# Moving the normalised tokens of a first stage into the image's buffer, with spread scatters and a store in four pieces

## The chip, the cores and the metric

The kernel runs on one core of one Trainium2 chip. The metric is the device time of one execution in microseconds, the median of three runs. Engines are named as in the profile: TensorE (PE), VectorE (DVE), ScalarE (ACT), GpSimd (POOL) and SyncE (SP), which here only issues DMAs.

## What is computed

Two blocks in a row on 8 images of 128 channels and 64 x 64 pixels. The change lies in the first half of the first block, the involution and the routing of its tokens to eight experts. Cut to that, with `_ln_c` a normalisation over channels of each pixel and `_ln_t` one over the channels of a token:

```python
x = x + _L0_conv_ref(_ln_c(x), ...)      # involution: 7x7 kernels made from each pixel
t = _to_tokens(x)                        # (8, 4096, 128)
t = t + _L0_ffn_ref(_ln_t(t), ...)       # switch FFN: one of 8 experts per token
# inside _L0_conv_ref
t = relu(bn(einsum('bchw,oc->bohw', x, w1) + b1))
wt = (einsum('bchw,oc->bohw', t, w2) + b2).reshape(B, G, K * K, H, W)
for i in range(K):
    for j in range(K):
        s = s + wt[:, :, i * K + j][:, :, None] * xg[:, :, :, i:i + H, j:j + W]
out = s * wt.sum(axis=2)[:, :, None]
# inside _L0_ffn_ref
idx = argmax(softmax(x @ gate_w + gate_b))
pos = running count of the tokens of the same expert, kept = pos < C
buf = zeros((E, C, D)).at[idx, pos].set(x, mode='drop')
```

After it come the experts, a 3x3 convolution block with a graph attention over 524288 edges, a second expert layer, and the output. The change touches none of these.

## The kernel before

The kernel is one program of several stages, each a block of its own in which every engine has its own list of instructions and engines wait for each other by semaphores. The first stage, `involution_and_routing`, takes the 8 images one after the other (`B`); the stage after it reads what the first has scattered to `xb`. VectorE also sorts the graph's edges in this stage, an eighth of the steps in each image (`starts`, `compare_step`).

An image is cut into 13 x 13 patches of 5 x 5 pixels (`PR` rows of `PR` patches, `NP` in all). For one image `i` the work is:

1. *Normalised image* `xp`: TensorE centres strips of the raw image `xr` (`centre_strips`), ScalarE squares them, VectorE takes the reciprocal and multiplies (`norm`). This is done for image `i + 1` inside image `i`.
2. *Hidden maps and taps*: TensorE (L383, L399), copied out of PSUM by ScalarE and VectorE (L519, L660).
3. *Patch rows*: GpSimd copies the rows of patches out of `xp` (`patches`, L309) into two alternating buffers that lie in `xr`; row `a` waits until the transposes of row `a - 2` are done. TensorE transposes four patches at a time (L411), ScalarE copies them (L485), TensorE multiplies them by the taps (L431) into two alternating PSUM banks, and ScalarE copies the sums (`sums`, L496) into `so`. There are 39 such sums (`NS`), three to a row.
4. *Scaling and residual*: when all sums are there and the image is in `xs` (`loaded`), VectorE multiplies `so` (L688) and adds it to the image in `xs` (L682, eight strips, counted by `x1_ready`). SyncE stores `xs` to `x1` (L269).
5. *Tokens*: TensorE multiplies the tiles of `xs` by a centring matrix with the gate's columns (L455), 32 tiles in 11 groups (`NG`) of three, in three PSUM banks used in turn. ScalarE copies a group to `ht` and squares it (L540, L543, counted by `tok_act`); VectorE takes the gate's logits and sums the squares (L700, L701, counted by `tok_dve`). TensorE's group `q` waits for both counts of group `q - 3`.
6. *Routing*: VectorE normalises `ht`, finds expert and slot of each token, and writes the 32 columns of slots `sidx` (L650, `slots_ready`).
7. *Scatter*: GpSimd issues 32 indirect DMAs (L318), each with 128 tokens from `ht` to `xb`, waits until they have landed, and counts `ht_free`. This happens inside image `i + 1`, after its patch rows 0 and 1 and before its row 2; that of the last image after the loop.

`ht` is a view of `so`: the tokens of image `i` lie where the sums of image `i + 1` are to go. So ScalarE waits for `ht_free` before its first sum of each image but the first:

```python
ht = so[:].rearrange("p a b -> p (a b)")[:, 0:TILES * TW].rearrange("p (t c) -> p t c", c=TW)
...
                        if i and not free:
                            act.wait_ge(ht_free, i)
                            free = True
                        sums(i, n)
```

SyncE's list for image `i` is: wait until all patches are transposed, load the raw image `i + 1` into `xr`; fill an eighth of `yb` with zeros; wait for all eight `x1_ready`, store `x1`; wait for the last token group and for the store, load image `i + 1` into `xs`. A token in `xb` has 129 values (`TW`): 128 channels and its number.

Of the kernel before, what the change touches and what calls it, by code (L numbers as in the profile page):

```python
# [10 lines left out]
ACT = mybir.ActivationFunctionType  # L11
AX = mybir.AxisListType
F32 = mybir.dt.float32
# [3 lines left out]
P = 128  # L17
B, H, W = 8, 64, 64
HW = H * W
M = B * HW  # L20
TILES = HW // P
NT = 512
LT = HW // NT
# [7 lines left out]
PR = -(-H // OUT)  # L31
# [82 lines left out]
TW = P + 1  # L114
# [3 lines left out]
def involution_and_routing(nc, scattered, x, x1, xb, yb, keep, edges, keys, sign, pick, ident, w):  # L118
# [3 lines left out]
    with ExitStack() as ctx:  # L122
        sb = lambda n, s, d: ctx.enter_context(nc.sbuf_tensor(f"a_{n}", s, d))
# [8 lines left out]
        TG = 3  # L132
        NG = -(-TILES // TG)
        CW = P + E0
        xs = sb("xs", [P, HW], F32)
        xr = sb("xr", [P, HW], F32)
        xp = sb("xp", [P, PI, PI], F32)
        hid = sb("hid", [P, OUT, OUT, NP], F32)
        taps = sb("taps", [P, NP, G * NOUT], F32)
        so = sb("so", [P, PO, PO], F32)  # L140
        ht = so[:].rearrange("p a b -> p (a b)")[:, 0:TILES * TW].rearrange("p (t c) -> p t c", c=TW)

        xq = [xr[:, z * PR * KIN:(z + 1) * PR * KIN] for z in range(2)]
        shared = sb("shared", [P, 3 * 4 * P], F32)
# [20 lines left out]
        square = shared[:, TILES * E0:TILES * E0 + 3 * TG * P].rearrange("p (u t c) -> p u t c", u=3, c=P)  # L165
# [11 lines left out]
        raw_loaded, loaded = sem("raw_loaded"), sem("loaded")  # L177
# [4 lines left out]
        zeroed, rows_zeroed, blank = sem("zeroed"), sem("rows_zeroed"), sem("blank")  # L182
# [17 lines left out]
        x1_ready = sem("x1_ready")  # L200
        x1_stored = sem("x1_stored")
        tok_psum = sem("tok_psum")
        tok_act = sem("tok_act")
# [7 lines left out]
        slots_ready = sem("slots_ready")  # L211
        ht_free = sem("ht_free")

        NB3 = -(-G * NOUT // 3)
        NX4 = -(-NP // 4)
        cols = [(0, 5), (5, 10), (10, 13)]
# [22 lines left out]
        rows_of = lambda a: a.rearrange("p (r w) -> p r w", w=W)  # L239
# [6 lines left out]
        @block.sync  # L246
        def _(sp):
            sp.dma_start(xr[:], x[0]).then_inc(raw_loaded, 16)
            for dst, src in ((w1t[:], w["w1t"]), (w2t[0:CR].rearrange("k g t -> k (g t)"), w["w2t"]),
                             (w2t[CR:CR + 1].rearrange("k g t -> k (g t)"), w["b2"]),  # L250
                             (bn[:, 0:5], w["bn"]), (gw[:], w["gate_w"]),
                             (gb[:], w["gate_b"].broadcast_to([P, E0]))):
                sp.dma_start(dst, src).then_inc(consts, 16)
            sp.dma_start(xs[:], x[0]).then_inc(loaded, 16)
            xbz = xb.rearrange("(q p r) d -> q p (r d)", q=8, p=P).rearrange("q p (r d) -> q p r d", d=2 * TW)
            ybz = yb.rearrange("(q p r) d -> q p (r d)", q=B, p=P).rearrange("q p (r d) -> q p r d", d=2 * P)
            sp.wait_ge(blank, 1)
            for q in range(8):
                sp.dma_start(xbz[q], blanks[:].unsqueeze(1).broadcast_to([P, SLOTS // (16 * P), 2 * TW])
                             ).then_inc(zeroed, 16)  # L260

            for i in range(B):
                if i + 1 < B:
                    sp.wait_ge(patch_psum, NX4 * (i + 1))
                    sp.dma_start(xr[:], x[i + 1]).then_inc(raw_loaded, 16)
                sp.dma_start(ybz[i], blanks[:, 0:2 * P].unsqueeze(1).broadcast_to([P, M // (2 * B * P), 2 * P])
                             ).then_inc(rows_zeroed, 16)
                sp.wait_ge(x1_ready, LT * (i + 1))
                sp.dma_start(x1[i], xs[:]).then_inc(x1_stored, 16)  # L269
                if i + 1 < B:  # L270
                    sp.wait_ge(tok_psum, NG * (i + 1))
                    sp.wait_ge(x1_stored, 16 * (i + 1))
                    sp.dma_start(xs[:], x[i + 1]).then_inc(loaded, 16)
            sp.wait_ge(x1_stored, 16 * B)
            sp.wait_ge(rows_zeroed, 16 * B)

        @block.gpsimd
        def _(pool):
            nc.gpsimd.memset(blanks[:], 0.0).then_inc(blank, 1)
            nc.gpsimd.memset(centre[:, 0:P], -1.0 / P).then_inc(setup, 1)  # L280
            nc.gpsimd.memset(pick[:], 0.0).then_inc(setup, 1)
            nc.gpsimd.memset(xp[:], 0.0).then_inc(setup, 1)
            nc.gpsimd.iota(part[:], pattern=[[0, 1]], base=0, channel_multiplier=1).then_inc(part_made, 1)
            nc.gpsimd.memset(onesb[:], 1.0).then_inc(setup, 1)
            nc.gpsimd.memset(upper[:], 1.0).then_inc(setup, 1)
            nc.gpsimd.memset(eps6[:], 1e-6).then_inc(setup, 1)
            nc.gpsimd.memset(eps5[:], 1e-5).then_inc(setup, 1)
            nc.gpsimd.iota(em8[:], pattern=[[1, E0]], base=-E0, channel_multiplier=0,
                           allow_small_or_imprecise_dtypes=True).then_inc(setup, 1)
            nc.gpsimd.iota(number[:], pattern=[[P, TILES]], base=-NOWHERE, channel_multiplier=1,  # L290
                           allow_small_or_imprecise_dtypes=True).then_inc(setup, 1)
            pool.wait_ge(setup, 9)

            nc.gpsimd.affine_select(out=centre[:, 0:P], in_=centre[:, 0:P], compare_op=ALU.not_equal,
                                    fill=1.0 - 1.0 / P, base=0, pattern=[[-1, P]],
                                    channel_multiplier=1).then_inc(setup, 1)
            nc.gpsimd.affine_select(out=pick[:], in_=pick[:], compare_op=ALU.not_equal, fill=1.0 / P, base=0,
                                    pattern=[[1, LT], [-1, LT]], channel_multiplier=0).then_inc(setup, 1)
            nc.gpsimd.affine_select(out=upper[:], in_=upper[:], compare_op=ALU.is_gt, fill=0.0, base=0,
                                    pattern=[[1, P]], channel_multiplier=-1).then_inc(setup, 1)  # L300
            pool.wait_ge(setup_v, 4)
            nc.gpsimd.memset(taps[:].rearrange("p a b -> p (a b)"), 0.0).then_inc(setup, 1)
            pool.wait_ge(setup, 13)

            def patches(i, a):
                if a >= 2:
                    pool.wait_ge(patch_psum, NX4 * i + (PR * (a - 1) - 1) // 4 + 1)
                rows = xp[:, OUT * a:OUT * a + IN]
                nc.gpsimd.tensor_copy(  # L309
                    xq[a % 2].rearrange("p (b r c) -> p b r c", r=IN, c=IN),  # L310
                    bass.AP(tensor=rows.tensor, offset=rows.offset,
                            ap=[list(rows.ap[0]), [OUT, PR], [PI, IN], [1, IN]])).then_inc(patch_rows, 1)

            def scatter(i):
                pool.wait_ge(slots_ready, i + 1)
                pool.wait_ge(zeroed, 128)
                for t in range(TILES):
                    nc.gpsimd.indirect_dma_start(  # L318
                        xb, bass.IndirectOffsetOnAxis(ap=sidx[:, t:t + 1], axis=0), ht[:, t], None,
                        bounds_check=SLOTS - 1, oob_is_err=False).then_inc(scattered, 16)  # L320
                pool.wait_ge(scattered, 16 * TILES * (i + 1))
                pool.sem_inc(ht_free, 1)

            for i in range(B):
                pool.wait_ge(normed, LT * (i + 1))
                for a in range(PR):
                    if a == 2 and i:
                        scatter(i - 1)
                    patches(i, a)
            scatter(B - 1)  # L330

        @block.tensor
        def _(pe):
# [129 lines left out]
        def _(act):  # L463
# [42 lines left out]
            for i in range(B):  # L506
# [15 lines left out]

                if i:
                    act.wait_ge(slots_ready, i)
                free = False
                for kind, n in order:
                    if kind == "patch":
                        patches(i, n)
                    else:
                        if i and not free:  # L530
                            act.wait_ge(ht_free, i)
                            free = True
                        sums(i, n)
                if i + 1 < B:
                    centred_strips(i + 1)
# [1 line left out]
                for q in range(NG):  # L537
                    act.wait_ge(tok_psum, NG * i + q + 1)
                    n = tiles_of(q)
                    nc.scalar.activation(ht[:, TG * q:TG * q + n, 0:P], group(q)[:, :, 0:P], ACT.Copy)  # L540
                    if q >= 3:
                        act.wait_ge(tok_dve, NG * i + q - 2)
                    nc.scalar.activation(square[:, q % 3, 0:n], group(q)[:, :, 0:P], ACT.Square).then_inc(tok_act, 1)  # L543
                act.wait_ge(tok_dve, NG * (i + 1))
                nc.scalar.activation(dev[:], se[:], ACT.Sqrt, bias=eps5[:], scale=1.0 / P).then_inc(tok_dev, 1)
            exp(B - 1)
# [2 lines left out]
        def _(dve):  # L549
# [106 lines left out]
            for i in range(B):  # L656
# [17 lines left out]

                dve.wait_ge(sum_act, NS * i + NS)
                dve.wait_ge(loaded, 16 * (i + 1))
                xv = rows_of(xs[:])

                def add(t):
                    dve.wait_ge(scaled, PR * i + (8 * t + 7) // OUT + 1)  # L680
# [1761 lines left out]
```

## Time and profile before

| | us |
|---|---|
| median of three runs | 8130.51 |
| lowest and highest run | 8129.3, 8148.41 |
| the profiled execution | 8119.96 |
| its span, first to last instruction | 8118.2 |

The profile is of one execution. Its page gives the busy time of each engine over the span: TensorE 7127.6 us (88%), VectorE 5290.3, GpSimd 5031.3, ScalarE 2133.9. These are sums over stages with different limits; for a change in one stage, the reader needs the stretch of that stage, and in it, for each engine, what it did in order of time and what ended each idle time. A row of the time order gives the start, the time taken, the engine, the line, the operation with output and inputs, the count of instructions merged in it, and in brackets the idle time before it and who released it. "POOLq L322" is the GpSimd sequencer's count `ht_free`.

### The profile page before, as it was taken

Reading aid. Unit: us, or ns where it says so; the run is one execution under the profiler, and the core shown is the slowest. Engines: PE = TensorE matmul, PEld = TensorE weight load, DVE = VectorE, ACT = ScalarE, POOL = GpSimd, SP = SyncE. Lnnn points to the kernel's source line nnn. Section 1 sums busy time; section 2 is a strip of 40 time slices with the busy share of each in tenths; the row PEclk is TensorE's granted clock in tenths of the full one; section 3 lists DMA queues with packets and bytes.
Section 4 is the critical chain, followed back from the end, with each engine's and each line's share of the span. In section 5 each row is a group of like instructions: output and inputs, shape, how many; then the busy total and the mean of one; then the engine's idle time right before and its main releaser. Section 6 shows DMA issues by size and latency. Waiting matters only on the chain. (4 is left out here: it accounts for less than half of the span.)

```text
span 8118.2 us, 97223 instructions
## 1 busy us (share of the span) xinstructions
PE 7127.6 (88%) x34853; PEld 5237.2 (65%) x34853; DVE 5290.3 (65%) x7812; ACT 2133.9 (26%) x4196; POOL 5031.3 (62%) x4822
## 2 busy tenths in 40 slices
PE   8887888699959999489999999999999999999668
PEld 5666666466624444267777777777777777777457
DVE  6666656477765443167777777777777677777588
ACT  5555665344412121011111111111111111111110
POOL 2343333577735553477777777777777777777473
PEclk9998999799979999799999999999999999999889
DMA  7111111222133343551111211111111121111257
GB/s 188 55 59 53 49 49 69 83 59 58 41 100 88 86 71 46 58 62 42 42 42 41 50 45 42 42 42 42 42 42 41 44 50 42 42 42 42 80 190 271
DMA packets 464347, 533.44 MB, mean 66 GB/s; under 512 B 243520, under 2 KB 386302, under 8 KB 441346
## 3 DMA queue, kind: packets, MB, share of 16 engines
q1 hardware_dynamic: 295202, 327.93, 15.2%
q0 software_dynamic: 149632, 72.60, 7.0%
q10 hardware_dynamic: 19296, 130.03, 4.0%
q8 instruction: 134, 2.20, 0.1%
q14 instruction: 83, 0.68, 0.0%
HBM read 263.12 MB, written 278.84 MB: 67 GB/s over the span
## 5 line engine op out<-in xcount | busy, mean ns | idle before, releaser
L1870 POOL DMA_INDIRECT e_row<-rows_dram,e_idx x3328 | 3164.3, 951 | 1022.5 <-issue 1013.9
L1765 PE MATMUL e_found<-e_pieces,e_hot 128*128 128x512 f32 x12288 | 3043.8, 400 | 0.0
L1765 PEld LDWEIGHTS e_found<-e_pieces,e_hot 128*128 128x128 f32 x12288 | 2245.7, 188 | 498.4
L1902 DVE TENSOR_TENSOR e_hot<-e_spread,e_lows 128x1024 fp32r<-128x1024 f32 x770 | 935.2, 1215 | 300.5 <-PE e_spread L1751 293.9
L1927 DVE TENSOR_TENSOR e_prod<-e_found,e_pick 128x512 f32<-128x512 f32 x768 | 530.2, 690 | 799.8 <-PE e_found L1765 794.4
L1835 ACT ACTIVATE e_ex<-e_dx 128x512 f32<-128x512 f32 x64 | 38.5, 601 | 2936.2 <-DVEq L1963 2936.2
L1932 DVE TENSOR_REDUCE e_row<-e_prod 128x16 f32<-128x512 f32 x768 | 785.3, 1023 | 0.0
L1778 PE MATMUL e_bank<-e_h,e_w 128*128 128x512 f32 x1024 | 521.0, 634 | 176.4 <-ACT e_hid L1825 176.4
L799 POOL DMA_INDIRECT yb_dram<-b_y,b_home x320 | 547.6, 1711 | 206.8 <-issue 103.9
L309 POOL COPY a_xr<-a_xp 128x1573 f32<-128x1573 f32 x104 | 208.4, 2009 | 701.3 <-DVE a_xp L593 404.6
L1787 PEld LDWEIGHTS e_bank<-e_w,e_hid 128*128 128x128 f32 x4096 | 498.7, 195 | 101.0 <-issue 101.0
L431 PE MATMUL a_bank<-a_taps,a_shared 128*128 128x100 f32 x2704 | 393.2, 285 | 162.7 <-ACT a_so L496 153.0
L1306 PE MATMUL c_conv<-c_xp,c_w 128*128 128x512 f32 x1152 | 517.3, 603 | 0.0
L1787 PE MATMUL e_bank<-e_w,e_hid 128*128 128x128 f32 x4096 | 496.8, 278 | 0.0
L1154 POOL DMA_INDIRECT v_dram<-c_ad,keep_first_i x256 | 257.7, 1007 | 356.5 <-ACT c_ad L1379 159.4
L431 PEld LDWEIGHTS a_bank<-a_taps,a_shared 128*128 128x128 f32 x2704 | 347.9, 197 | 195.8 <-ACT a_so L496 178.3
L318 POOL DMA_INDIRECT xb_dram<-a_so,a_sidx x256 | 300.9, 1175 | 237.7 <-DVE a_sidx L650 156.5
L1778 PEld LDWEIGHTS e_bank<-e_h,e_w 128*128 128x128 f32 x1024 | 188.5, 200 | 368.9 <-ACT e_hid L1825 252.1
L1751 PEld LDWEIGHTS e_spread<-keep_ident,e_code 128*128 128x128 f32 x1540 | 285.9, 189 | 184.4 <-DMA e_att<-in_conv_att_src 109.2
L1751 PE MATMUL e_spread<-keep_ident,e_code 128*128 128x128 f32 x1540 | 296.8, 274 | 119.5 <-DMA e_att<-in_conv_att_src 109.1
L1306 PEld LDWEIGHTS c_conv<-c_xp,c_w 128*128 128x128 f32 x1152 | 215.9, 192 | 280.1 <-issue 279.2
L1476 DVE TENSOR_TENSOR c_xs<-c_xs,c_rl 128x512 f32<-128x512 f32 x64 | 44.4, 694 | 532.2 <-ACT c_rl L1336 531.9
(393 smaller groups left out, 10008.2 us busy)
## 6 DMA issues: line engine op xcount, KB each, us to landing
ys_dram<-e_y ACTq DMA_DIRECT2D x64, 1024.0 KB, 3.9
f_ye<-ys_dram SPq DMA_DIRECT2D x64, 1024.0 KB, 6.2
e_row<-rows_dram,e_idx POOLq DMA_INDIRECT x3328
res_dram<-e_st ACTq DMA_DIRECT2D x64, 768.0 KB
xb_dram<-a_blanks SPq DMA_DIRECT2D x8, 2580.0 KB
b_tok<-xb_dram SPq DMA_DIRECT2D x80, 258.0 KB, 2.8
a_xr<-in_x SPq DMA_DIRECT2D x8, 2048.0 KB, 9.3
a_xs<-in_x SPq DMA_DIRECT2D x8, 2048.0 KB, 8.2
```

What stands on the lines that cost most here:

```text
L318: nc.gpsimd.indirect_dma_start(xb, bass.IndirectOffsetOnAxis(ap=sidx[:, t:t + 1], axis=0), ht[:, t], None, bounds_check=SLOTS - 1, oob_is_ ...
L431: mm = nc.tensor.matmul(bank[6 + v % 2][:, (b - b0) * G * NOUT:(b - b0 + 1) * G * NOUT], xt[:, u % 3, z % 4, :], taps[:, z, :], start=True ...
L799: nc.gpsimd.indirect_dma_start(yb, bass.IndirectOffsetOnAxis(ap=home[:, n % 4, k:k + 1], axis=0), y[:, n % 2, k], None, bounds_check=M - 1 ...
L1306: mm = nc.tensor.matmul(convb[n % 2][:], w9[:, k], xp[:, i % 2, 8 * s + a:8 * s + a + 8, b:b + W], start=(k == 0), stop=(k == K3 * K3 - 1))
L1751: nc.tensor.matmul(spread[:], code[:, s, j:j + 1].broadcast_to([P, P]), ident[:], start=True, stop=True).then_inc(code_spread, 1)
L1765: mm = nc.tensor.matmul(found[k % 2][:].rearrange("p s c -> p (s c)"), hot[:, k % 2, g], pieces[:, q, g].rearrange("p s c -> p (s c)"), st ...
L1778: nc.tensor.matmul(bank[m % UPB][:], w1[:, e, f * P:(f + 1) * P], h[:, s], start=True, stop=True).then_inc(up_psum, 1)
L1787: mm = nc.tensor.matmul(bank[UPB + n % DNB][:, t], hid[:, n % 2, f, t], w2[:, n % NE, f], start=(f == 0), stop=(f == NF1 - 1))
L1870: nc.gpsimd.indirect_dma_start(row[:, s, u], None, rows, bass.IndirectOffsetOnAxis(ap=idx[:, s, u:u + 1], axis=0)).then_inc(gath[s], 16)
L1902: nc.vector.tensor_tensor(hot[:, k % 2], spread[:].unsqueeze(1).broadcast_to([P, HG, P]), lows[:].unsqueeze(2).broadcast_to([P, HG, P]), A ...
L1927: nc.vector.tensor_tensor(prod[:, k % 2], found[k % 2][:], pick[:, j].unsqueeze(2).broadcast_to([P, HS, HF]), ALU.mult).then_inc(masked, 1)
L1932: nc.vector.tensor_reduce(row[:, s, UP + j, 0:HF], prod[:, k % 2].rearrange("p s c -> p c s"), AX.X, ALU.add).then_inc(picked, 1)
```

## The change

`ht` moves from `so` to the buffer of the image: `xs` becomes the first 4096 columns of a buffer `xall` of 32 x 129 columns, and `ht` is a view of all of `xall`. From that follow:

- ScalarE's wait for `ht_free` before its sums goes.
- A token group is written over columns of the image, shifted by one column per tile. So ScalarE's copy of group `q` waits until TensorE has read group `q + 1`, and that of group 0 until the whole image has been stored to `x1`. ScalarE now squares first and copies second, and `tok_act` is counted by the copy.
- The store to `x1` is cut into four pieces, each issued when two more strips are added; it counts 64.
- The load of the next image into `xs` waits for `ht_free`, that is until the scatters of this image have landed.
- GpSimd's scatters are spread: 22 of them (`AHEAD`) follow patch row 1, one more follows each later row until all 32 are out, and the wait for their landing stands after the last row.

```diff
-        xs = sb("xs", [P, HW], F32)
+        xall = sb("xs", [P, TILES * TW], F32)
+        xs = xall[:, 0:HW]
...
-        ht = so[:].rearrange("p a b -> p (a b)")[:, 0:TILES * TW].rearrange("p (t c) -> p t c", c=TW)
+        ht = xall[:].rearrange("p (t c) -> p t c", c=TW)
...
+        AHEAD = 22
...
-                sp.wait_ge(x1_ready, LT * (i + 1))
-                sp.dma_start(x1[i], xs[:]).then_inc(x1_stored, 16)
+                for q in range(4):
+                    sp.wait_ge(x1_ready, LT * i + 2 * (q + 1))
+                    c = slice(2 * q * NT, 2 * (q + 1) * NT)
+                    sp.dma_start(x1[i][:, c], xs[:, c]).then_inc(x1_stored, 16)
                 if i + 1 < B:
-                    sp.wait_ge(tok_psum, NG * (i + 1))
-                    sp.wait_ge(x1_stored, 16 * (i + 1))
-                    sp.dma_start(xs[:], x[i + 1]).then_inc(loaded, 16)
-            sp.wait_ge(x1_stored, 16 * B)
+                    sp.wait_ge(ht_free, i + 1)
+                    sp.dma_start(xs, x[i + 1]).then_inc(loaded, 16)
+            sp.wait_ge(x1_stored, 64 * B)
...
             for i in range(B):
                 pool.wait_ge(normed, LT * (i + 1))
+                sent = 0
                 for a in range(PR):
-                    if a == 2 and i:
-                        scatter(i - 1)
                     patches(i, a)
-            scatter(B - 1)
+                    if a and i:
+                        if a == 1:
+                            pool.wait_ge(slots_ready, i)
+                            pool.wait_ge(zeroed, 128)
+                        upto = TILES if a == PR - 1 else min(TILES, AHEAD + a - 1)
+                        scatter(i - 1, sent, upto)
+                        sent = upto
+                if i:
+                    scatter_ended(i - 1)
+            pool.wait_ge(slots_ready, B)
+            scatter(B - 1, 0, TILES)
+            scatter_ended(B - 1)
...
-                        if i and not free:
-                            act.wait_ge(ht_free, i)
-                            free = True
                         sums(i, n)
...
-                    nc.scalar.activation(ht[:, TG * q:TG * q + n, 0:P], group(q)[:, :, 0:P], ACT.Copy)
                     if q >= 3:
                         act.wait_ge(tok_dve, NG * i + q - 2)
-                    nc.scalar.activation(square[:, q % 3, 0:n], group(q)[:, :, 0:P], ACT.Square).then_inc(tok_act, 1)
+                    nc.scalar.activation(square[:, q % 3, 0:n], group(q)[:, :, 0:P], ACT.Square)
+                    act.wait_ge(tok_psum, NG * i + min(q + 2, NG))
+                    if q == 0:
+                        act.wait_ge(x1_stored, 64 * (i + 1))
+                    nc.scalar.activation(ht[:, TG * q:TG * q + n, 0:P], group(q)[:, :, 0:P], ACT.Copy).then_inc(tok_act, 1)
```

`scatter(i, first, last)` now issues the scatters of the tiles `first` to `last - 1`, and `scatter_ended(i)` holds the wait for their landing and the count of `ht_free`.

## Rows read from the trace of the kernel before

**Rows 1.** The page's first line: span and instructions.

```profile
span 8118.2 us, 97223 instructions
```

**Rows 2.** Busy time by window (then clock, DMA share, GB/s): the stage's middle.

```profile
200.00:1440.00 1240.00, 991.72 (x6070) 780.48 (x6068) 758.02 (x1011) 708.52 (x1889) 445.70 (x317) 0.92 0.16 55
```

**Rows 3.** Groups by line, first stage: busy, mean ns, idle before, releasers.

```profile
L496 ACT COPY a_so<-a_bank 32x125 f32<-32x125 f32 (+1 forms) x1248 | 313.8, 251 | 150.4 <-POOLq L322 137.1 <-PE a_bank L431 0.8
```

**Rows 4.** ScalarE in order of time: start, us, instruction, idle before it.

```profile
622.38 1.11 ACT L496 COPY a_so<-a_bank 32x125 f32<-32x125 f32 x4 [19.20 <-POOLq L322]
...
625.65 0.60 ACT L485 ACTIVATE a_shared<-a_bank 121x512 f32<-121x512 f32 x1 [0.53 <-PE a_bank L411]
...
628.20 0.60 ACT L485 ACTIVATE a_shared<-a_bank 121x512 f32<-121x512 f32 x1 [1.14 <-PE a_bank L411]
```

**Rows 5.** TensorE by window: busy, granted clock, DMA share, GB/s.

```profile
626.00:628.00 2.00, 2.00 (x11) 0.50 0.00 0
...
630.00:632.00 2.00, 1.82 (x17) 1.00 0.00 0
```

**Rows 6.** GpSimd in order of time, the same image.

```profile
573.34 0.98 POOL L318 DMA_INDIRECT xb_dram<-a_so,a_sidx  x1 [15.35 <-DVE a_sidx L650]
...
600.23 1.89 POOL L318 DMA_INDIRECT xb_dram<-a_so,a_sidx  x1 [0.30 <-issue]
...
602.42 1.97 POOL L318 DMA_INDIRECT xb_dram<-a_so,a_sidx  x1 [0.30 <-issue]
...
629.88 2.11 POOL L309 COPY a_xr<-a_xp 128x1573 f32<-128x1573 f32 x1 [5.07 <-PE a_bank L411]
...
654.39 1.75 POOL L309 COPY a_xr<-a_xp 128x1573 f32<-128x1573 f32 x1 [1.90 <-PE a_bank L411]
...
674.48 1.57 POOL L309 COPY a_xr<-a_xp 128x1573 f32<-128x1573 f32 x1 [2.88 <-PE a_bank L411]
```

**Rows 7.** GpSimd, last image: its longest scatter and its longest patch copy.

```profile
1309.68 2.91 POOL L318 DMA_INDIRECT xb_dram<-a_so,a_sidx  x1 [0.30 <-issue]
...
1349.71 3.69 POOL L309 COPY a_xr<-a_xp 128x1573 f32<-128x1573 f32 x1 [2.21 <-PE a_bank L411]
```

**Rows 8.** VectorE, the same image: end of its sorting, start of its scaling.

```profile
650.98 2.59 DVE L74 TENSOR_TENSOR keys<-keys 128x1024 f32<-128x1024 f32 x1
...
653.50 1.21 DVE L75 TENSOR_TENSOR keys<-keys 128x1024 f32<-128x1024 f32 x1
...
687.92 1.30 DVE L688 TENSOR_TENSOR a_so<-a_so,a_bank 128x325 f32<-128x325 f32 x3 [33.21 <-ACT a_so L496]
```

**Rows 9.** The token strips of one image on three engines.

```profile
711.17 2.35 PE L455 MATMUL a_bank<-a_centre,a_xs 128*128 128x136 f32 x18
...
712.23 0.49 ACT L540 ACTIVATE a_so<-a_bank 128x384 f32<-128x384 f32 x1
...
717.12 0.49 ACT L540 ACTIVATE a_so<-a_bank 128x384 f32<-128x384 f32 x1 [2.49 <-PE a_bank L455]
...
718.03 0.18 DVE L700 COPY a_shared<-a_bank 128x24 f32<-128x24 f32 x1 [0.92 <-ACT a_shared L543]
...
718.13 0.54 DVE L701 TENSOR_REDUCE a_se<-a_shared 128x3 f32<-128x384 f32 x1
...
724.13 0.39 ACT L540 ACTIVATE a_so<-a_bank 128x256 f32<-128x256 f32 x1
```

**Rows 10.** DMA issues by line: KB each, median us to landing.

```profile
a_xs<-in_x SPq DMA_DIRECT2D x8, 2048.0 KB, 8.2
...
x_dram<-a_xs SPq DMA_DIRECT2D x8, 2048.0 KB, 7.0
```

**Rows 11.** DMA issues on SyncE's queue, and ScalarE in the last image.

```profile
698.09 0.33 SPq L269 DMA_DIRECT2D x_dram<-a_xs  x1
...
1409.06 0.33 SPq L269 DMA_DIRECT2D x_dram<-a_xs  x1
...
1409.07 0.49 ACT L540 ACTIVATE a_so<-a_bank 128x384 f32<-128x384 f32 x1 [10.21 <-DVE a_xs L682]
```

More of the change, by code:

```diff
@@ L253, in _ @@
                 sp.dma_start(dst, src).then_inc(consts, 16)
-            sp.dma_start(xs[:], x[0]).then_inc(loaded, 16)
+            sp.dma_start(xs, x[0]).then_inc(loaded, 16)
             xbz = xb.rearrange("(q p r) d -> q p (r d)", q=8, p=P).rearrange("q p (r d) -> q p r d", d=2 * TW)
@@ L312, in patches, with scatter @@
                             ap=[list(rows.ap[0]), [OUT, PR], [PI, IN], [1, IN]])).then_inc(patch_rows, 1)
[L314 to L317, printed above, removed]
+            def scatter(i, first, last):
+                for t in range(first, last):
                     nc.gpsimd.indirect_dma_start(
@@ L320, in scatter, with scatter_ended @@
                         bounds_check=SLOTS - 1, oob_is_err=False).then_inc(scattered, 16)
+            def scatter_ended(i):
                 pool.wait_ge(scattered, 16 * TILES * (i + 1))
@@ L524, in _ @@
                     act.wait_ge(slots_ready, i)
-                free = False
                 for kind, n in order:
@@ L676, in _ @@
                 dve.wait_ge(loaded, 16 * (i + 1))
-                xv = rows_of(xs[:])
+                xv = rows_of(xs)
                 def add(t):
```

## The prediction

> **What bounds the kernel now.** I read the page's first line for the span [rows 1], then a table of windows over the first stage, then the groups by line, and at last one image engine by engine. The profiled execution took 8119.96 us, 1.76 us more than its span; the median of the three plain runs is 8130.51, so 10.5 us above it. I make the sum against the profiled execution and then shift it by these 10.5 us.
>
> The change touches only the first stage, about the first 1480 us. In its middle no engine is full: TensorE is busy 992 us of 1240, VectorE 758, ScalarE 709, GpSimd 446 [rows 2]. So images hand work from engine to engine, and what counts is which wait ends last. The reader should look at the copy of the patch sums into `so` (L496): ScalarE sat idle 137.1 us before it, all of it released by GpSimd's count `ht_free` (L322), in the seven images that have a predecessor [rows 3]. In one image the wait is 19.20 us [rows 4]. It is no spare time: TensorE has two PSUM banks for the sums, fills both, and then waits for ScalarE to empty one; VectorE finished sorting at 654.7 and sat idle 33.21 us for the last sum [rows 8]. All three engines thus wait for 32 scatters, issued in one piece from 573.34 on, 1.28 us apart ((600.23 - 573.34) / 21) and later up to 2.27 us apart [rows 6].
>
> **The wait that goes.** Tokens leave `so`, so the sums need no `ht_free`. ScalarE was ready at 622.38 - 19.20 = 603.18 [rows 4]; TensorE had the first sum done, since it fills two banks before it stops. Hence minus 137.1 us over seven images. What is late next is ScalarE itself: from its first sum at 622.38 to VectorE's start at 687.92 [rows 4, 8] it takes 65.5 us for 13 rows of patches, and four rows take 20.09 us (654.39 to 674.48 [rows 6]), 5.02 a row. This pace is unchanged.
>
> **The clock behind the wait.** After the pause TensorE ran with a granted clock of 0.50, its lower level of 1.2 GHz, and was back at 1.00 by 630 [rows 5]. In this time ScalarE waited for it 0.53 and 1.14 us [rows 4]. Without the pause the clock stays up, as I take it: 1.67 x 7 = 11.7 us more. Bounds: nothing, or half of the five slow microseconds, 2.5 x 7 = 17.5.
>
> **Scatters behind the patch rows.** GpSimd now copies rows 0 and 1, issues 22 scatters, then one scatter after each row. The 22nd is the one at 600.23, done at 602.1 [rows 6]; the copy of row 2 (2.11 us for its like) then ends near 604.3, while TensorE still has most of the 26 patches of rows 0 and 1 ahead of it. Later rows: GpSimd waits at least 1.90 us before a copy [rows 6], and a scatter with its issue takes 0.30 + 0.98 to 0.30 + 1.97 us. At worst it is 0.4 us late, against a buffer of one row (5.02 us) that TensorE works on meanwhile. I cost it at nothing. Beside the longer sorting steps of the last image a scatter took 2.91 and a copy 3.69 us [rows 7]; a row that pairs usual values from there (3.0 + 2.3) is 0.3 us too slow, which gives the bound 0.3 x 11 rows x 7 = 23 us.
>
> On this point a page speaks. Trace: the scatter takes 0.98 us, and 1.89 to 1.97 once VectorE sorts [rows 6]. The Trainium skill, SBUF — State Buffer, section "Who interferes with whom", calls the port pair of VectorE and GpSimd an exclusive lock, and infers that a `tensor_tensor` does not hold up descriptor generation. By that inference the moved scatters would cost 1.28 us each, and GpSimd could never set the pace; the rows differ, so the measurement decides, and the rival below keeps its chance.
>
> **The token strips.** ScalarE now squares first, waits for TensorE's next group, and copies into the image's buffer; only then is VectorE released. Queued behind that wait is all of ScalarE's token work, and VectorE's sums and the next normalisation wait for it. Before, a PSUM bank came round every three groups: seven groups took 717.12 to 724.13, 1.00 us each [rows 9], so a turn took 3.0 us, of which TensorE's group is 0.78 (2.35 / 3), ScalarE's two passes 0.98, VectorE 0.64 (718.03 to 718.67), and 0.6 are left for handovers. Now the copy of group q needs TensorE's group q+1, which needs VectorE's sum of group q-2: the square falls out of the turn, but only two groups share it, (3.0 - 0.49) / 2 = 1.26 a group. Eight groups at 0.26 more, and the last copy behind its square with 0.39, make 2.5 us an image, 20 for eight. Bounds: 0.5 x 8 = 4, if only the reversed passes count; or, with TensorE at its lower clock throughout (0.78 becomes 1.56, the turn 3.29), 0.64 x 8 groups + 0.39 = 5.5 an image, 44 in all.
>
> **The store in four pieces.** The first copy of an image waits for all of `x1` to land. The store is issued at 698.09 and lands 7.0 us later [rows 10, 11], 705.1; ScalarE gets to the tokens at 712.23 [rows 9]. The centring of the next image hides it with 7 us to spare, and three of the pieces leave earlier still. Should this cover go, it costs up to 7.0 us an image. In the last image it is gone: no centring stands between, and store and first copy start together (1409.06 and 1409.07 [rows 11]). There I take 4 us between 0 and 7.0, since only the last quarter leaves that late. Three more issues of 0.33 us on SyncE cost nothing; it is waiting anyway.
>
> **The image's load.** It now waits for all scatters of the image to land, so it leaves after GpSimd's last patch copy instead of before routing. On that copy's clock: end 676.05 [rows 6], plus 8.2 us [rows 10] is 684.3, and VectorE needs it at 687.92 [rows 8]. All three shift together; 3.6 us remain, less a few tenths of handover. Behind it on SyncE's queue stands the load of the raw image, which waits for the last patches and is issued about when this one has landed. Cost nothing; each microsecond beyond the slack costs 7.
>
> **VectorE's sorting** had 33.2 us of slack, and 33.2 - 20.9 = 12.3 remain. A sorting step takes 1.21 us, and 2.59 beside a patch copy [rows 8]; four more copies now meet it, 5.5 us, still covered.
>
> **The sum.** -137.1 - 11.7 + 20 + 4 = -124.8 us. From 8119.96 that is 7995.2; beside the median 8130.51 it is 8005.7. I predict 8006.
>
> **Rivals.**
> - *Token strips at the lower clock.* TensorE pauses more often there, as 2.49 us before one copy show [rows 9]. Then 44 in place of 20: 8030. Against it: the clock did come back in the longer phases around.
> - *The sort becomes the bound.* If each of the 10 remaining scatters stretched a sorting step as a copy does, 14 x 1.38 = 19.3 us against 12.3 of slack: 7.0 x 7 = 49 us, 8055. Against it: of the rows only the step beside a copy is long.
> - *GpSimd sets the pace: slower.* Its place is each row from 2 on: copy, issue, scatter, issue. From 6.64 us a row (5.02 + 124.8 / 77) the gain is gone, from 6.96 the kernel is slower by more than 0.3%. At the longest pieces of the last image, 3.69 + 0.30 + 2.91 + 0.30 = 7.2 [rows 7], it costs 2.18 x 77 = 168 against the gain of 124.8: 8174. For it: scatters and copies both lengthen beside the sort. Against it: usual pairs need 4.0 to 5.3 us.
> - *The wait changes its name only.* The new wait for `x1` or for the image's load takes the place of the old one; that needs 18 us late in each image, beyond both slacks, and the time stays near 8130. The rows give the two transfers 7.0 and 8.2 us, so this is unlikely.
>
> **Chances.** Forecast 0.70; lower clock in the strips 0.12; sort 0.10; GpSimd's pace 0.04; the wait renamed 0.04. A measurement of this kernel can tell 0.3%, 24 us, from no change. So faster 0.92, within 0.3% 0.04, slower 0.04. Range: all unknowns at their cheap ends give -137.1 - 17.5 + 4 = -150.6, 7980, and 10 us less if the run falls as the profiled one did: 7970. The dear side reaches past the first two rivals: 8060. This leaves out the last two, 0.08, and some of the edges.
>
> **What would show it.** Right: no idle time of ScalarE before L496 put down to GpSimd, the slots of successive images ready some 19 us closer together, granted clock 1.00 through the sums, ScalarE's first token copy without a wait for the store except in the last image, VectorE still waiting for ScalarE before L688. Wrong: idle TensorE transposes waiting for GpSimd's copies (pace), VectorE waiting for the image's load, or token strips more than 5 us longer.

## The result

The changed kernel takes 7996.85 us (median of four runs, 7975.67 to 8014.46) against 8132.24 for the kernel before beside it: ratio 0.983, interval 0.9814 to 0.9846, 135 us less. In a second session it took 7996.96 against 8126.39, ratio 0.9837 (0.9824 to 0.9851). The forecast was 8006, a gain of 124.8; 8006 lies between the lowest and the highest run. The profiled execution's span fell from 8118.2 to 7989.7 us, by 128.5.

From the groups by line of the first stage after (busy us, mean ns, idle time before, its releasers): the sums' copy, ScalarE's copy of the transposed patches, the sums and the transposes on TensorE, and the scaling:

```profile
L509 ACT COPY a_so<-a_bank 32x125 f32<-32x125 f32 (+1 forms) x1248 | 314.5, 252 | 13.4 <-PE a_bank L444 0.7
...
L498 ACT ACTIVATE a_shared<-a_bank 121x512 f32<-121x512 f32 (+1 forms) x344 | 200.3, 590 | 41.1 <-PE a_bank L424 35.0
...
L444 PE MATMUL a_bank<-a_taps,a_shared 128*128 128x100 f32 x2704 | 382.5, 279 | 27.9 <-ACT a_so L509 17.8 <-ACT a_shared L498 7.1
...
L424 PE MATMUL a_bank<-keep_ident,a_xr 128*121 128x128 f32 x1352 | 210.1, 278 | 7.8 <-POOL a_xr L312 7.8
...
L700 DVE TENSOR_TENSOR a_so<-a_so,a_bank 128x325 f32<-128x325 f32 x104 | 46.6, 487 | 54.7 <-ACT a_so L509 54.7
```

Before the sums' copy stood 150.4 us of idle time, 137.1 of it released by GpSimd's count [rows 3]; now 13.4, none of it GpSimd's. TensorE's wait for that copy (L444) is 17.8 us in all. VectorE still waits for the last sum, 54.7 us in all, where one wait alone was 33.21 [rows 8].

From the time order of both traces the stage splits so, summed over the images. A token strip is counted here from ScalarE's first pass over a token group to its square root behind the last group. Slots of the last image are ready at 1434.96 before and 1307.29 after, 127.7 us earlier, so what follows the first stage takes the same time in both but for 0.9 us. The last column has the prediction's terms; that of the sums is its term for the clock.

```
us                                            before    after   change   predicted
slots ready to first sum, 7 images             355.1    220.1   -134.9     -137.1
first to last sum, 7 images                    458.0    451.6     -6.4      -11.7
   of these, images 1 to 6                     393.3    382.6    -10.7
   of these, the last image                     64.7     69.0     +4.3
token strips, 8 images                         100.2    116.2    +16.0      +24
```

The three lines add up to -125.3 us; the missing 2.4 lie in the routing and in the first image.

TensorE's windows in the sums of image 3, counted from 0 (busy, granted clock, DMA share, GB/s), and GpSimd in the same image, with the issue of the image's load on SyncE's queue:

```profile
566.00:568.00 2.00, 2.00 (x18) 1.00 0.00 0
...
574.00:576.00 2.00, 2.00 (x21) 1.00 0.00 0
```

```profile
562.76 0.98 POOL L319 DMA_INDIRECT xb_dram<-a_xs,a_sidx  x1 [0.30 <-issue]
567.07 2.14 POOL L312 COPY a_xr<-a_xp 128x1573 f32<-128x1573 f32 x1 [3.33 <-PE a_bank L424]
569.37 1.78 POOL L319 DMA_INDIRECT xb_dram<-a_xs,a_sidx  x1 [0.16 <-issue]
...
587.22 2.52 POOL L312 COPY a_xr<-a_xp 128x1573 f32<-128x1573 f32 x1 [2.70 <-PE a_bank L424]
...
596.46 1.70 POOL L312 COPY a_xr<-a_xp 128x1573 f32<-128x1573 f32 x1
...
616.47 2.20 POOL L312 COPY a_xr<-a_xp 128x1573 f32<-128x1573 f32 x1 [0.63 <-PE a_bank L424]
...
617.24 0.33 SPq L276 DMA_DIRECT2D a_xs<-in_x  x1
```

The clock is 1.00 where it was 0.50 at the start of the sums [rows 5]. After the 22nd scatter GpSimd waits 3.33 us for TensorE before it may copy row 2; later copies wait between nothing, at 596.46, and 2.70 us, at 587.22, where at least 1.90 had been idle before [rows 6].

### The profile page after: what moved, and what is told of

Its sections match the earlier page's. It is cut to its first block and busy times, and to the rows that moved or that the text cites. A ratio compares the mean times of both kernels' runs of the same rounds, so it can differ in the third digit from the quotient of the medians.

```text
span 7989.7 us, 97304 instructions
## 1 busy us (share of the span) xinstructions
PE 7120.7 (89%) x34853; PEld 5221.1 (65%) x34853; DVE 5327.8 (67%) x7812; ACT 2136.4 (27%) x4196; POOL 5064.7 (63%) x4822
## 5 line engine op out<-in xcount | busy, mean ns | idle before, releaser
L319 POOL DMA_INDIRECT xb_dram<-a_xs,a_sidx x256 | 319.0, 1246 | 232.1 <-DVE a_sidx L662 161.1
L444 PE MATMUL a_bank<-a_taps,a_shared 128*128 128x100 f32 x2704 | 382.5, 279 | 27.9 <-ACT a_so L509 17.8
L1176 POOL DMA_INDIRECT keys<-dsts_dram,keep_last_i x256 | 261.4, 1021 | 213.3 <-DVE c_frst L1460 97.5
```

What stands on the lines that cost most here:

```text
L319: nc.gpsimd.indirect_dma_start(xb, bass.IndirectOffsetOnAxis(ap=sidx[:, t:t + 1], axis=0), ht[:, t], None, bounds_check=SLOTS - 1, oob_is_ ...
L444: mm = nc.tensor.matmul(bank[6 + v % 2][:, (b - b0) * G * NOUT:(b - b0 + 1) * G * NOUT], xt[:, u % 3, z % 4, :], taps[:, z, :], start=True ...
```

## The experiments

**Do the two parts count alone?** `all_scatters_after_row1` keeps the move and takes the spreading away, `ahead_27` half of it.

```diff
-        AHEAD = 22
+        AHEAD = 32
```

In `ahead_27` the number is 27.

> The changed kernel with AHEAD = 32: all scatters of an image stand after patch row 1 again, as in the kernel before; the tokens stay in the image's buffer and ScalarE has no wait for them. It separates the move of the tokens from the spreading of the scatters. Theory (both parts count: without the wait, GpSimd's queue is what would come late next): the copy of patch row 2 starts behind 32 scatters instead of 22, some 16 us later than in the changed kernel (10 scatters at 1.28 to 2.27 us); TensorE and ScalarE have work for some 5 us of that, so each of seven images loses 10 to 12 us: 8065 to 8085, sums of an image 74 to 76 us instead of 63.7, and TensorE's transposes wait for GpSimd's copies. Rival A (the move alone brings it, the spreading is decoration): 7997, sums still 63.7. Rival B (the spreading alone brings it): near 8132.

> The changed kernel with AHEAD = 27, between 22 and 32. Theory: the copy of row 2 starts about 7 us later than with 22, of which some 5 are slack: sums of 64 to 67 us instead of 63.7, 1 to 3 us an image, 8000 to 8020. Rival (the loss grows with each scatter ahead of row 2, no slack): half of what AHEAD = 32 loses.

Measured: 8112.68 us, ratio 0.9976 (0.9963 to 0.9989), and 8061.39 (one run). Both lie above what I expected. With 32 the sums of an image take 78.8 to 86.7 us, with 27 they take 70.5 in five images and 74.0 and 78.0 in two, instead of 63.7. GpSimd's copy of row 2 and TensorE's wait behind it, first with all 32 scatters ahead, then with 27:

```profile
615.64 1.69 POOL L312 COPY a_xr<-a_xp 128x1573 f32<-128x1573 f32 x1
...
617.48 1.18 PE L424 MATMUL a_bank<-keep_ident,a_xr 128*121 128x128 f32 x4 [14.58 <-POOL a_xr L312]
```

```profile
587.04 1.70 POOL L312 COPY a_xr<-a_xp 128x1573 f32<-128x1573 f32 x1
...
588.89 1.18 PE L424 MATMUL a_bank<-keep_ident,a_xr 128*121 128x128 f32 x4 [5.21 <-POOL a_xr L312]
```

The first scatters of these images start at 568.25 and 549.13, so row 2 is copied 47.4 and 37.9 us after them, against 31.3 with 22 (535.81 to 567.07): 16.1 and 6.7 us later, and the sums of these images take 16.7 and 6.8 us longer. The loss is the delay, nearly one for one. The 5 us of slack that I expected do not exist: the only slack is the 3.33 us that GpSimd waits with 22. And without the spreading the move is worth 0.24%: TensorE's wait for the patches takes the place of ScalarE's wait for the scatters. So rival A, that the move alone brings the gain, falls. The time is nearer to what rival B foretold, 8132, but 19 us below it; and that the spreading alone brings the gain has no run of its own (with the tokens still in `so` the first sum would wait for scatters that stand behind patch rows which wait for sums, and no engine could go on). The two parts bring the gain together.

**What do the new waits cost?** `wait_put_back` takes the changed kernel, puts all scatters after row 1 and ScalarE's wait back, and so leaves only the costs.

```diff
                             pool.wait_ge(zeroed, 128)
-                        upto = TILES if a == PR - 1 else min(TILES, AHEAD + a - 1)
-                        scatter(i - 1, sent, upto)
-                        sent = upto
-                if i:
-                    scatter_ended(i - 1)
+                            scatter(i - 1, 0, TILES)
+                            scatter_ended(i - 1)
...
+                        if i and n == 0:
+                            act.wait_ge(ht_free, i)
                         sums(i, n)
```

> The changed kernel with the scatters and the wait for their landing after patch row 1, and ScalarE's wait for that before its first sum put back: only the costs of the change are left (reversed token passes, store before the first copy, later load), none of its gain. Theory: the kernel before plus some 1.25 us an image in the token strips and 2 to 3 us more in the last image: 8132 + 12 = 8144, slots 49 to 53 us ahead of the first sum as before, strips 14 us. Rival (the new waits cost nothing): 8132, strips 12 to 13 us. Rival (they cost what the prediction summed, 24 us): 8156.

Measured: 8143.73 us, ratio 1.0013 (1.0003 to 1.0022); 10.5 us above the kernel before in that session. ScalarE's idle time is back:

```profile
L505 ACT COPY a_so<-a_bank 32x125 f32<-32x125 f32 (+1 forms) x1248 | 314.3, 252 | 146.8 <-POOLq L325 132.4 <-PE a_bank L440 1.5
```

The strips take 114.7 us for eight images against 100.2. So the costs are small but clear of nothing: the interval of the ratio is 2 to 18 us, the strips lose 14.5, and the predicted 24 is too much.

The pause also brings the low clock back. In image 3 of this run TensorE does nothing from 612 to 628, and at the start of the sums its granted clock is 0.50:

```profile
630.00:632.00 2.00, 2.00 (x12) 0.50 1.00 426
```

The sums of images 1 to 6 take 396.2 us here and 382.6 in the changed kernel.

**How thin is the load's slack?** `ahead_16` leaves six scatters for after the last row.

```diff
-        AHEAD = 22
+        AHEAD = 16
```

> The changed kernel with AHEAD = 16: six scatters are left for after the last patch row, so the image's load leaves some 9 us later (6 x 1.14 and 2.3 to landing, counted from the end of the last copy). It tests the slack of the load that the prediction put at 3.6 us and the trace of the changed kernel at 4.3. Theory (the slack is that thin): VectorE waits for the load 4 to 10 us in each of seven images: 8030 to 8065, and the raw image's load behind it on SyncE's queue is late as well. Rival (the load is hidden anyway): 7997 and no wait of VectorE for it. The earlier copy of row 2 gains nothing by either, since TensorE does not wait for it.

Measured: 8071.56 us, ratio 0.9924 (0.9907 to 0.994). VectorE now waits for the load in each of the seven images, 6.8 to 8.9 us after the last sum:

```profile
653.91 0.33 SPq L276 DMA_DIRECT2D a_xs<-in_x  x1
654.29 0.43 SPq L267 DMA_DIRECT2D a_xr<-in_x  x1
...
662.07 1.30 DVE L700 TENSOR_TENSOR a_so<-a_so,a_bank 128x325 f32<-128x325 f32 x3 [14.45 <-DMA a_xs<-in_x]
```

The raw image's load stands right behind it, and the scaling takes 1 us longer as well. The time is a little above the expected range, by the expected mechanism. In the changed kernel the load leaves at 617.24, lands 8.4 us later (median) and is needed at 629.9: 4.3 us remain (VectorE's start stands at 629.94 in the time order).

**One store or four?**

```diff
-                for q in range(4):
-                    sp.wait_ge(x1_ready, LT * i + 2 * (q + 1))
-                    c = slice(2 * q * NT, 2 * (q + 1) * NT)
-                    sp.dma_start(x1[i][:, c], xs[:, c]).then_inc(x1_stored, 16)
+                sp.wait_ge(x1_ready, LT * (i + 1))
+                sp.dma_start(x1[i], xs).then_inc(x1_stored, 16)
```

> The changed kernel with the store of the image in one piece. Theory (the cover of the next image's centring hides either form; only the last image shows the store): no change for images 0 to 6, in the last image ScalarE's wait for the store grows from 2.2 to 6 or 7 us: 4 us in all, which no time shows but the trace does. Rival (the four pieces are needed): a wait for the store before the tokens of every image.

Measured: 7993.77 us (one run). Only the last image waits; its first token copy with one store, then in the changed kernel:

```profile
1282.31 0.49 ACT L553 ACTIVATE a_xs<-a_bank 128x384 f32<-128x384 f32 x1 [5.83 <-DMA x_dram<-a_xs]
```

```profile
1279.10 0.49 ACT L555 ACTIVATE a_xs<-a_bank 128x384 f32<-128x384 f32 x1 [2.18 <-DMA x_dram<-a_xs]
```

Its strip takes 19.7 us instead of 15.7; of the others six take 14.1 here and five there. The four pieces are worth 4 us in one image; no time shows it.

**What sets the token strips?** `four_banks` gives the groups a fourth PSUM bank; `before_four_banks` does the same to the kernel before.

```diff
-        group = lambda q: bank[1 + q % 3][:, 0:tiles_of(q) * CW].rearrange("p (t c) -> p t c", c=CW)
+        group = lambda q: bank[(1, 2, 3, 7)[q % 4]][:, 0:tiles_of(q) * CW].rearrange("p (t c) -> p t c", c=CW)
...
-                    if q >= 3:
-                        pe.wait_ge(tok_act, NG * i + q - 2)
-                        pe.wait_ge(tok_dve, NG * i + q - 2)
+                    if q >= 4:
+                        pe.wait_ge(tok_act, NG * i + q - 3)
+                        pe.wait_ge(tok_dve, NG * i + q - 3)
```

> The changed kernel with a fourth PSUM bank (bank 7) for the token groups, so that TensorE's group q waits for group q - 4 instead of q - 3. Theory (the reversed passes cost time because only two groups share a turn of a bank): three groups share it again, ScalarE with its two passes (0.97 us a group) sets the pace, and a strip takes 12 to 13 us instead of 14.1: 10 to 16 us less in all, 7981 to 7987, below what times can tell, so the trace decides. Rival (the cost lies in the order of the passes and their waits): strips stay at 14.1 us.

> The changed kernel itself, beside the next one on one chip. Expected near 7997, a ratio to the kernel before of 0.983, token strips of 14.1 us.

> The changed kernel with the fourth PSUM bank for the token groups, once more, for a ratio of the two from one chip. Its strips took 11.1 us against 14.1, so 8 x 3.0 = 24 us less than the changed kernel are expected from the first stage: near 7973. If the first result was partly chance of the later stages, the difference lies nearer to 10.

> The kernel before with a fourth PSUM bank for its token groups and nothing else. It asks whether the reversed passes of the change cost what a strip lost, or whether the banks alone set it. Theory (banks alone, ScalarE's two passes the pace): strips of 11 to 12 us here too, down from 12.2 to 13.3, and no change elsewhere: 8120 to 8125. Rival (the order of the passes matters beyond the banks): strips clearly under 11 us, or no change at all.

Measured: 7969.88 us, ratio 0.9804 (0.9784 to 0.9824); again 7965.75, 0.9797 (0.9784 to 0.9811), beside 7996.96 and 0.9837 (0.9824 to 0.9851) for the changed kernel. So this version beats both, by 31 us the changed one, which is more than the 10 to 16 and the 24 that I expected. In the profiled executions of the second session its first stage is 27.4 us shorter, of which the strips give 23.3; the rest was not traced to a cause. `before_four_banks`: 8106.96 (one run), below the expected 8120 to 8125. TensorE's token groups in the changed kernel and with four banks:

```profile
658.17 1.63 PE L468 MATMUL a_bank<-a_centre,a_xs 128*128 128x136 f32 x12 [2.64 <-DVE a_se L713]
...
660.46 1.70 PE L468 MATMUL a_bank<-a_centre,a_xs 128*128 128x136 f32 x12 [0.66 <-ACT a_xs L555]
...
662.74 1.70 PE L468 MATMUL a_bank<-a_centre,a_xs 128*128 128x136 f32 x12 [0.59 <-ACT a_xs L555]
```

```profile
644.34 3.05 PE L468 MATMUL a_bank<-a_centre,a_xs 128*128 128x136 f32 x24
...
649.33 5.28 PE L468 MATMUL a_bank<-a_centre,a_xs 128*128 128x136 f32 x40 [1.94 <-DVE a_se L713]
```

With three banks two groups (12 matmuls) go every 2.28 us (660.46 to 662.74), each pair after a wait for ScalarE's copy: 1.14 us a group. With four the last seven groups (40 matmuls) run without such a wait, and a strip takes 11.1 us instead of 14.1 (12.6 in one image, 13.4 in the last). In the kernel before, a fourth bank brings 10.5 to 10.7 in four of the first seven images and 12.1 to 12.3 in three, instead of 12.2 to 13.3. So three banks set the pace of the strips. With four, the order of the passes costs 11.11 - 10.72, about 0.4 us, the last copy behind its square.

**Why is the last image longer?** `short_last_sort` gives it about half the usual sorting steps.

```diff
-        starts = [SORTED_A * i // B for i in range(B + 1)]
+        starts = [2 * SORTED_A * i // (2 * B - 1) for i in range(B)] + [SORTED_A]
```

> The changed kernel with half the usual number of sorting steps in the last image and the rest spread over the others. Theory (in the last image GpSimd sets the pace, 5.78 us a row, because copies and scatters both wait behind the longer sorting steps there): the sums of the last image fall from 69.0 us to 65 to 67, GpSimd has idle time before its later copies again, and the sums of the others stay at 63.7, as long as VectorE keeps ahead (7 us of slack, a step takes about 5). Rival (the last image is longer for another reason, such as the missing work of a next image): 69.0 us as before.

Measured: 8000.46 us (one run). The sums of the last image fall from 69.0 to 66.0 us, and those of image 6, which got the long steps, rise from 64.0 to 67.5. In the last image GpSimd's copies stand 5.77 us apart as long as the steps last; after that they wait for TensorE again:

```profile
1227.12 2.76 POOL L312 COPY a_xr<-a_xp 128x1573 f32<-128x1573 f32 x1
...
1232.89 2.76 POOL L312 COPY a_xr<-a_xp 128x1573 f32<-128x1573 f32 x1
...
1252.03 1.56 POOL L312 COPY a_xr<-a_xp 128x1573 f32<-128x1573 f32 x1 [1.96 <-PE a_bank L424]
```

So GpSimd sets the pace there, and the long sorting steps set GpSimd's.

## Why the prediction was right, and where it was off

- *The wait that goes* was sized right: 137.1 predicted, 134.9 found. That ScalarE's work is next, at an unchanged pace, holds in the time: six images take 63.7 to 64.0 us for their sums, where 65.5 less 1.67 for the clock was forecast, and ScalarE's idle time before them is gone. That ScalarE alone sets this pace is not shown. In image 3 (566.2 to 630.0) TensorE is busy 60.7 and ScalarE 59.5 of 63.8 us, and each waits a little for the other; no run made one of them faster by itself.
- *The clock*: in images 1 to 6 the sums are 10.7 us shorter in all, with the clock at 1.00. The size is near the predicted 11.7. It comes and goes with the pause: in `wait_put_back` the sums are long again and the clock is low at their start. That the clock is the whole of it was not run apart.
- *Scatters behind the patch rows, at nothing*: true to within a few microseconds for 22 scatters, but not for the reason given. I wrote that TensorE still had most of 26 patches ahead of it. In fact the transposes run ahead of the sums and need row 2 at once; nothing is lost because the 22nd scatter ends 3.33 us before TensorE releases the copy. Ten scatters more cost 116 us (sums of 567.5 us in all instead of 451.6).
- *GpSimd sets the pace* came true in one image of seven: 5.77 us a row in the last, where 5.02 is what the sums need. Its sums take 69.0 us, 4.3 more than before and 5.3 more than those of the other images. The prediction's bound, 0.3 us a row for 11 rows, would have been 3.3 in an image.
- *Token strips*: 20 and, for the store, 4 predicted; 16.0 measured, 11.1 in the first seven images and 5.0 in the last, the wait for the store in it. The term was over-sized: two groups share a turn, as predicted, but the turn is 2.28 us, not 2.5, so 1.14 a group instead of 1.26. The rival of the lower clock shows in one image of the profile: image 6 takes 16.0 us, with 0.50 granted for part of it; the images before it take 13.9 to 14.1. From the windows, busy and clock, image 3 and image 6:

```profile
660.00:664.00 4.00, 2.96 (x22) 1.00 0.00 0
1132.00:1136.00 4.00, 4.00 (x17) 0.50 0.02 4
```

- *The store*: hidden in images 0 to 6 as predicted; in the last one the wait is 2.2 us, where 4 was taken.
- *The load*: slack 4.3 against 3.6 predicted. *VectorE's sorting*: 12.3 less 5.5, so 6.8, of slack predicted; 5.5 found in five of the seven images, 9.9 and 15.6 in the last two.

The sum of the terms was 3.7 us short of the profiled difference (124.8 and 128.5), and this closeness is partly luck, because errors cancel: the strips with the store were 8 us too dear, the last image's pace was taken at nothing and costs 4.3, and the wait and the clock came out 3.2 smaller; the rest lies in the routing, the first image and the later stages.

## What to carry to other kernels

When a buffer shared by two stages makes one engine wait for a DMA queue, moving the buffer is half the work: the queue that issued those DMAs also issues what the stage needs next, and here the move alone brought 0.24% of a possible 1.7%. Place the moved work by the idle time in front of the next item of its queue (3.33 us here); beyond that, nearly every microsecond of delay was lost. And a copy that must wait for the next group shortens the ring of PSUM banks by one: count groups in a turn, and add a bank where one is free (31 us here, 23 of them seen in the strips).

## What the runs showed of the hardware

- GpSimd and VectorE can fall into step. In the last image of the changed kernel, as long as the sorting steps last, GpSimd has no wait put down to another engine, and a row takes 5.77 us (copy 2.76, scatter 2.85, a gap of 0.16); VectorE's sorting steps beside them alternate between 3.53 and 2.28 us, 5.77 from one pair to the next. GpSimd first, then VectorE:

```profile
1223.32 2.85 POOL L319 DMA_INDIRECT xb_dram<-a_xs,a_sidx  x1 [0.16 <-issue]
1226.17 2.76 POOL L312 COPY a_xr<-a_xp 128x1573 f32<-128x1573 f32 x1
1229.09 2.85 POOL L319 DMA_INDIRECT xb_dram<-a_xs,a_sidx  x1 [0.16 <-issue]
```

```profile
1225.23 2.28 DVE L90 TENSOR_TENSOR keys<-keys 128x2048 f32<-128x2048 f32 x1
1227.55 3.53 DVE L89 TENSOR_TENSOR keys<-keys 128x2048 f32<-128x2048 f32 x1
1231.00 2.28 DVE L90 TENSOR_TENSOR keys<-keys 128x2048 f32<-128x2048 f32 x1
```

  The copy at 1226.17 starts under a step of 2.28 us and ends 1.42 us after it; the step behind it, begun at 1227.55 under the copy, takes 3.53; the scatter at 1229.09 starts under that step and ends 0.86 us after it. So each piece looks as if it began its own work when the other engine's piece ended. The Trainium skill, SBUF — State Buffer, "Who interferes with whom", has the exclusive lock, and this agrees with it. Its inference that a `tensor_tensor` does not hold up the descriptors of a DMA from GpSimd does not foretell these scatters, which take 0.98 us alone, 1.78 behind steps of 1024 columns and 2.85 behind steps of 2048. Whether making the descriptors is held up, or the reading of the slots `sidx` from SBUF, no run separates.
- A count that stands behind a copy in GpSimd's list need not wait for that copy to end. In six of the seven images the load is issued while the last copy runs; in image 3 the load that `ht_free` releases was issued at 617.24, while the copy that began at 616.47 ran until 618.67. So the load left 1.4 us earlier than the prediction had it, counting from the end of that copy.
